# Value projection by seven products for eight, with four key jobs between the second product and the third

**Profile.** How to read it: one execution, slowest core, us unless ns; L and a number is a source line. 1 busy time by engine, 2 the same in 40 slices (tenths; PEclk the granted TensorE clock), 3 DMA queues, 4 the chain that set the end, 5 groups by cost and what they waited for, 6 DMA issues and landing times.

```text
span 574.5 us, 8936 instructions
## 1 busy us (share of the span) xinstructions
PE 566.9 (99%) x2782; PEld 474.9 (83%) x2782; DVE 369.2 (64%) x655; ACT 328.9 (57%) x981; POOL 288.6 (50%) x296
## 2 busy tenths in 40 slices
PE   8999999999999999999999999999999999999997
PEld 6888888888888888888888888888888888878885
DVE  3773120477776778667776876676777667778654
ACT  5345466475757665566656466657665566654421
POOL 1558597664766483446525562636283413534331
PEclk9999999999999999999999999999999999999999
DMA  8978746346533653554446345543643536332301
GB/s 286 337 203 239 260 125 237 92 156 193 154 115 102 200 147 87 149 154 144 112 131 188 112 112 154 155 120 101 199 141 88 150 86 211 76 91 57 111 37 56
DMA packets 78258, 84.28 MB, mean 147 GB/s; under 512 B 8434, under 2 KB 51442, under 8 KB 77956
## 3 DMA queue, kind: packets, MB, share of 16 engines
q1 hardware_dynamic: 78212, 83.72, 49.4%
HBM read 54.33 MB, written 29.36 MB: 146 GB/s over the span
## 4 chain that ended last, share of the span: by engine, by line
PE 93%; DVE 4%; ACT 1%; DMA 1%; issue 1%; POOL 0%; SPq 0%; DVEq 0%; ACTq 0%
PE out_ps L1314 29%; PE score_ps L1288 9%; PE qx_ps L1226 5%; PE qx_ps L1225 5%; PE qx_ps L1224 5%; PE att_ps L1224 4%; PE att_ps L1226 4%; PE att_ps L1225 4%; PE qy_ps L1226 4%; PE qy_ps L1225 4%; PE qy_ps L1224 4%; PE score_ps L1224 2%; PE score_ps L1225 2%; PE score_ps L1226 2%; PE qy_ps L1387 2%; PE out_ps L1226 1%
## 5 line engine op out<-in xcount | busy, mean ns | idle before, releaser
L808 ACT ACTIVATE prob<-score_ps,neg_max 128x128 f32<-128x128 f32 x256 | 90.7, 366 | 132.0 <-DVE neg_max L1049 132.0
L564 POOL TENSOR_TENSOR wq_lo<-sum_q,wq_hi 128x256 fp32r<-128x256 f32 x64 | 53.3, 839 | 116.1 <-ACT wq_hi L711 116.0
L1314 PE MATMUL out_ps<-wo_hi,ot_hi 128*128 128x512 f32 x224 | 87.6, 391 | 0.0
L1314 PE MATMUL out_ps<-wo_hi,ot_lo 128*128 128x512 f32 x224 | 87.4, 390 | 0.0
L1314 PE MATMUL out_ps<-wo_lo,ot_hi 128*128 128x512 f32 x224 | 87.1, 389 | 0.0
L564 POOL TENSOR_TENSOR wq_lo<-raw_q,wq_hi 128x256 fp32r<-128x256 f32 x48 | 42.9, 902 | 34.8 <-ACT wq_hi L711 34.8
L1075 DVE SCALAR_TENSOR_TENSOR ot_lo<-att_ps,bias_v,ot_hi 128x512 fp32r<-128x512 f32 x64 | 47.0, 734 | 13.0 <-ACT ot_hi L821 11.6
L821 ACT ACTIVATE ot_hi<-att_ps,bias_v 128x512 fp32r<-128x512 f32 x64 | 44.9, 701 | 18.2 <-PE att_ps L1226 17.2
L985 DVE TENSOR_TENSOR pt_lo<-pt_raw,pt_hi 128x512 fp32r<-128x512 f32 x58 | 50.4, 868 | 6.0 <-ACT pt_hi L711 5.6
L1224 PE MATMUL qx_ps<-xn_hi,wq_hi 128*128 128x512 f32 x128 | 53.0, 414 | 0.0
L1084 DVE TENSOR_TENSOR y<-out_ps,y 128x512 f32<-128x512 f32 x64 | 43.4, 678 | 13.6 <-PE out_ps L1314 12.6
(11 more groups left out here) (202 smaller groups left out, 1360.7 us busy)
## 6 DMA issues: line engine op xcount, KB each, us to landing
pt_kept<-turned SPq DMA_DIRECT2D x256, 64.0 KB, 1.8
pt_raw<-pt_kept SPq DMA_DIRECT2D x64, 256.0 KB, 2.7
raw_q<-in_wq SPq DMA_DIRECT2D x32, 256.0 KB, 3.6
raw_o<-in_wo SPq DMA_DIRECT2D x32, 256.0 KB, 3.6
v_kept<-vst SPq DMA_DIRECT2D x16, 256.0 KB, 4.1
k_kept<-kst SPq DMA_DIRECT2D x12, 256.0 KB, 3.4
ctx_raw<-in_ctx_t SPq DMA_DIRECT2D x8, 256.0 KB, 5.6
raw_v<-in_wv SPq DMA_DIRECT2D x8, 256.0 KB, 5.0
```

Source lines behind the costliest of these rows:

```text
L564: return nc.gpsimd.tensor_tensor(dst, a, b, ALU.subtract)
L808: last = nc.scalar.activation(prob[:, h, :], score_ps[:, par, h * P:(h + 1) * P], ACT.Exp, bias=neg_max[:, par, h:h + 1], accum_out=exp_su ...
L1314: ins = nc.tensor.matmul(out_ps[:, :], s[:, par, cols], m, start=(h == 0 and i == 0), stop=(h == H - 1 and i == 2))
```

**Timings so far.**

- median of 3 runs: 575.57 us (575.37 to 576.83)
- profiled execution, its span: 576.6 us, 574.5 us
- TensorE matmul busy: 566.9 us (99% of the span), 2782 matmuls
- VectorE, ScalarE, GpSimd busy: 369.2, 328.9, 288.6 us (64%, 57%, 50%)
- TensorE busy from 0 to 10 us: 7.55 of 10 us, granted clock 1.00
- TensorE busy from 10 to 110 us: 100 of 100 us, granted clock 1.00
- first value job: its store by ScalarE begins: 11.53 us
- first query product: its store by ScalarE begins: 87.22 us

**Computes.**

```python
# x, ctx: (8, 128, 512); Wq: (512, 4096); Wkv: (512, 2048); Wo: (4096, 512); 32 query heads, 8 key and value heads of 128
def xattn(query, kv):                       # query = layernorm(x), kv = ctx
    q = (query @ Wq + bq).reshape(B, L, 8, 4, 128)
    k_, v_ = jnp.split(kv @ Wkv + bkv, 2, axis=-1)   # keys and values: 1024 columns each
    k, v = k_.reshape(B, L, 8, 128), v_.reshape(B, L, 8, 128)
    attn = softmax(einsum('blkgd,bmkd->bkglm', q, k) / sqrt(128))
    return einsum('bkglm,bmkd->blkgd', attn, v).reshape(B, L, 4096) @ Wo + bo
x = x + xattn(layernorm(x), ctx)
x = x + ffn(layernorm(x))                   # a base product and four gated low-rank experts
```

**Modification.** The value projection is taken as a product of 2 by 2 blocks: batches 0 to 3 over 4 to 7, the two halves of the 512 inputs, and the two halves of the columns. It is made in seven block products, each over four pairs of batches (six matmuls of 512 columns a pair), from sums of blocks of the context and of the weights. Products 1, 6, 7, 4 add up in the banks that the query products use later, products 2, 5, 3 in the four job banks. The partial results stand in memory that holds the split x (`xn_hi`, `xn_lo`) afterwards. The order of the key jobs is changed, four of them run after product 2, and the order of work on every engine is written anew.

```diff
-JOBS = ([("v", b) for b in range(B)] + [("k", n) for n in range(4)] + ...
-NORMS = {9: (4, 5), 11: (6, 7)}
-SPLITS = {11: 0, 14: 1, 18: 2, 21: 3}
+V_ORDER = [1, 2, 6, 7, 4, 5, 3]
+V_PAIRS = B // 2
+CTX_SUMS = [6, 7, 5, 3]
+K_ORDER = [(0, 0), (1, 0), (0, 1), (1, 1)] + [(g, half) for g in range(2, G) for half in range(2)]
+K_LAST = [K_ORDER.index((g, 1)) for g in range(G)]
+K_BANK = [m % 4 for m in range(12)] + [2, 3, 2, 3]
+EARLY_K = 12
+HIGH_K = {K_LAST[g - 2]: g for g in range(2, G)}
+SPLITS = {4: 0, 5: 1, 7: 2, 8: 3}
...
+        with ExitStack() as values:          # the place of xn_hi and xn_lo
+            raw_v = sb("raw_v", [P, C, 2, HID], within=values)
+            one_ctx, two_wv, sc_hi, sc_lo = ...
+            v_right = sb("v_right", [P, V_PAIRS, HID], within=values)
+            v_lower = sb("v_lower", [P, V_PAIRS, HID], within=values)
...
 # the queue of transfers (SyncE)
+            for w in range(V_PAIRS):
+                spill_first(w)
+            spill_k(0)
+            spill_k(1)
+            for j in range(4, B):
+                load_x(j)
+            spill_k(2)
+            load_wk(4)
+            spill_k(3)
+            load_wk(5)
+            swap_x(0)
+            for w in range(V_PAIRS, 2 * V_PAIRS):
+                spill_first(w)
+            read_x(0)
+            for w in range(V_PAIRS):
+                spill_second(w)
+            swap_x(1)
+            for w in range(V_PAIRS, 2 * V_PAIRS):
+                spill_second(w)
+            read_x(1)
+            for h in range(H):
+                load_q(0, h)
+            for m in range(4, EARLY_K):
+                spill_k(m)
...
 # GpSimd
+            low_k(0)
+            low_k(1)
             for b in range(4, B):
                 ctx_low(b)
+            low_ctx_sum(6)
+            low_ctx_sum(7)
+            low_k(2)
+            low_k(3)
...
             x_low(0)
             x_low(1)
+            sums(0, "a")
             low_k(4)
             x_low(2)
+            x_low(3)
             low_k(5)
...
 # ScalarE
+            def high_v(prod):
+                k = V_ORDER.index(prod)
...
+                act.wait_ge(v_done, V_PAIRS * (k - 1))
+                copy(wv_hi[:, k % 2, :, :], wv_raw[prod]).then_inc(wv_hi_done, 1)
...
             def split_x(i):
...
+                if i == 0:
+                    act.wait_ge(v_done, V_DONE)
+                    act.wait_ge(sum_spilled, 16 * 2 * V_PAIRS)
...
+            high_ctx_sum(6)
+            high_v(6)
+            act.wait_ge(bias_in, 16)
+            store_k(0)
+            high_ctx_sum(7)
+            store_k(1)
+            high_v(7)
+            store_k(2)
+            high_k(2)
+            store_k(3)
+            high_k(3)
...
+            for p in range(V_PAIRS):
+                store_vx(4, p)
+            high_v(3)
+            act.wait_ge(small_in, 5 * 16)
+            for m in range(4, EARLY_K):
+                store_k(m)
+                if m in HIGH_K:
+                    high_k(HIGH_K[m])
+                if m in SPLITS:
+                    split_x(SPLITS[m])
+                    split_sums(SPLITS[m])
...
 # VectorE
+            sum_ctx(5)
+            sum_ctx(6)
+            sum_wv(5)
+            sum_wv(6)
+            sum_ctx(7)
+            low_v(6)
+            store_first(0)
+            sum_wv(7)
+            store_first(1)
+            low_v(7)
+            store_first(2)
+            store_first(3)
+            sum_wv(4)
+            sum_ctx(3)
             selectors()
...
+            add_vy(3, 0)
+            add_vy(3, 1)
+            first_norm(4)
+            add_vy(3, 2)
+            first_norm(5)
+            add_vy(3, 3)
+            first_norm(6)
+            first_norm(7)
+            for i in range(B // 2):
+                x_sums(i)
+                x_sums_low(i)
...
 # TensorE
+            def key_job(m):
+                g, half = K_ORDER[m]
+                if m < 4:
+                    pe.wait_ge(vy_stored, m + 1)
+                elif m < 8:
+                    pe.wait_ge(vy_stored, 2 * V_PAIRS + K_BANK[m] + 1)
+                else:
+                    pe.wait_ge(*job_freed(K_BANK[m], m))
...
+                pe.wait_ge(wk_lo_done, g + 1)
...
+            for prod in V_ORDER:
+                for p in range(V_PAIRS):
+                    value_product(prod, p)
+                if prod == 2:
+                    for m in range(4):
+                        key_job(m)
+            pe.wait_ge(vx_stored, 4 * V_PAIRS)
+            for m in range(4, EARLY_K):
+                key_job(m)
...
```

More of the change, by code:

```diff
@@ L39 @@
 WARM_UP = 8
[L43 to L48, removed]
+V_ORDER = [1, 2, 6, 7, 4, 5, 3]
+V_PAIRS = B // 2
+V_DONE = len(V_ORDER) * V_PAIRS
+CTX_SUMS = [6, 7, 5, 3]
[3 more added lines that the diff above has]
+EARLY_K = 12
+LATE_JOBS = {-3: (12, 13), -2: (14, 15)}
+HIGH_K = {K_LAST[g - 2]: g for g in range(2, G)}
 ROWS = [0, 4, 1, 5, 2, 6, 3, 7]
-NORMS = {9: (4, 5), 11: (6, 7)}
-SPLITS = {11: 0, 14: 1, 18: 2, 21: 3}
-SWAPS, READS = {7: 0, 13: 1}, {9: 0, 17: 1}
+SPLITS = {4: 0, 5: 1, 7: 2, 8: 3}
 FIRST_ORDER = [("a", 1), ("b", 1), ("a", 2), ("b", 2), ("a", 6), ("b", 6), ("a", 7), ("b", 7),
@@ L111, in sem @@
             return stack.enter_context(nc.semaphore(name))
+        with ExitStack() as values:
+            raw_v = sb("raw_v", [P, C, 2, HID], within=values)
+            one_ctx = sb("one_ctx", [P, 2, HALF], within=values)
+            two_wv = sb("two_wv", [P, 2, HID], within=values)
+            sc_hi = sb("sc_hi", [P, 2, 2, HALF], F32R, values)
+            sc_lo = sb("sc_lo", [P, 2, 2, HALF], F32R, values)
+            v_right = sb("v_right", [P, V_PAIRS, HID], within=values)
+            v_lower = sb("v_lower", [P, V_PAIRS, HID], within=values)
         xn_hi = sb("xn_hi", [P, 7, 2, HALF], F32R)
@@ L168, in build @@
             xt_sum = sb("xt_sum", [P, 4, 2, P], within=first)
[L169 to L171 removed]
+            spare = sb("spare", [P, 4 * HID], within=first)
+            wv_hi = sb("wv_hi", [P, 2, 2, HID], F32R, first)
+            wv_lo = sb("wv_lo", [P, 2, 2, HID], F32R, first)
             vst = sb("vst", [P, 3, HID], within=first)
             kst_third = sb("kst_third", [P, HALF], within=first)
+        two_ctx = spare[:, 0:2 * HALF].rearrange("p (c n) -> p c n", c=2)
+        three_ctx = spare[:, 2 * HALF:4 * HALF].rearrange("p (c n) -> p c n", c=2)
+        xt_next = spare[:, :].rearrange("p (a r k i) -> p a r k i", a=H, r=H, k=H)
         wo_hi = sb("wo_hi", [P, H, HID], F32R)
@@ L241, in build @@
         x_in = [sem(f"x_in{j}") for j in range(B)]
-        rawv_in = [sem(f"rawv_in{c}") for c in range(C)]
+        rawv_in, rawv_more = [sem(f"rawv_in{c}") for c in range(C)], [sem(f"rawv_more{i}") for i in range(2)]
         rawk_in = [sem(f"rawk_in{i}") for i in range(2)]
@@ L245, in build @@
         rawo_in = [sem(f"rawo_in{h}") for h in range(H)]
-        v_spilled = [sem(f"v_spilled{i}") for i in range(3)]
+        v_spilled, sum_spilled = [sem(f"v_spilled{i}") for i in range(3)], sem("sum_spilled")
+        first_spilled = sem("first_spilled")
         k_spilled = [sem(f"k_spilled{i}") for i in range(3)]
@@ L288, in build, with job_freed, vx_count, v_spills @@
         block = stack.enter_context(nc.Block())
[L290 to L297, removed]
+        def job_freed(bank, before=len(K_ORDER)):
+            return k_stored, max(m for m in range(before) if K_BANK[m] == bank) + 1
+        def vx_count(prod, p):
+            return V_PAIRS * (1, 6, 7, 4).index(prod) + p + 1
+        def v_spills(i, stored=V_PAIRS):
+            return 16 * len(range(i, stored, 3))
+        def v_products(prod):
+            return V_PAIRS * (V_ORDER.index(prod) + 1)
+        def wv_lows(prod):
+            k = V_ORDER.index(prod)
+            return 2 * k + 2 if k < 2 else k + 3
         def k_buffer(m):
@@ L358, in blocks_of, with ctx_block, by_batch, wv_block @@
             return tile.rearrange("p c (a i) -> p c a i", a=H)
-        xt = [by_head(xt_raw[:, :, j % 4, :, :]) for j in range(B)]
+        xt = [by_head((xt_raw if j < 4 else xt_next)[:, :, j % 4, :, :]) for j in range(B)]
+        def ctx_block(tile, i, j):
+            return tile[:, 4 * i:4 * i + 4, 2 * j:2 * j + 2, :].rearrange("p b c n -> p c b n")
+        def by_batch(tile):
+            return tile.rearrange("p c (b n) -> p c b n", b=V_PAIRS)
+        def wv_block(i, j):
+            return raw_v[:, 2 * i:2 * i + 2, j, :]
+        ctx_sum = {5: one_ctx[:, :, :], 6: two_ctx, 7: three_ctx, 3: two_ctx}
+        wv_raw = {1: wv_block(0, 0), 2: wv_block(1, 0), 6: two_wv[:, :, :], 7: wv_block(0, 1), 4: wv_block(1, 0),
+                  5: wv_block(0, 0), 3: wv_block(1, 1)}
         def heads(pt):
@@ L458, in _ @@
             load_ctx(0)
-            for c in range(C):
-                load_v(0, c)
-            for b in range(1, B):
+            load_v(0, 0)
+            load_v(0, 1)
+            for b in range(1, 4):
+                load_ctx(b)
+            load_v(0, 2)
```

(118 more changed lines are left out.)

188 lines of the change are left out of this document (119 added, 69 removed).

**After the run.** Run time went up by 6.5%.

The kernel became slower: 613.71 us median (611.8 to 614.19, 4 runs) against 576.09 us of the kernel before beside it (575.37 to 576.83, 4 runs), a ratio of 1.0647 (95% interval 1.0618 to 1.0676), or 37.6 us. The profiled execution took 611.8 us, its span is 609.9 us.

The account below looks back on a forecast made before the run. TensorE was taken to bound the kernel before. Savings of 6.8 us against waits of 3, 3.9, 2, 12.8 and 2.6 us gave +17.5, taken as 16.5 for overlap: 592.0 us, range 584.0 to 599.0.

Parts of the forecast that it names:

- The saving: TensorE in the value products: 168 matmuls stand for 192, so 24 fewer, worth 5.4 us.
- The earlier start: First product: it needs two weight chunks instead of four, so it begins about 1.4 us earlier.
- The pauses: New TensorE waits before key jobs 0, 2, 8, 10 and around product 3: 3, 3.9, 12.8, 2.6 and 2 us.
- Before key job 0: Bank of product 2 freed by VectorE behind five sums and a low part, 1.36 us each: about 3 us late.
- before key job 2: VectorE's store comes after product 7's low part, whose high part ScalarE writes after storing key job 1: 3.9 us idle.
- before product 3: Spills of product 4 stand behind the first swap of x, holding up ScalarE and product 3 by about 2 us.
- before key job 10: Key job 10 waits in the same way as key job 8, about 2.6 us.
- The largest pause: Before key job 8: splitting x needs all values spilled, then splits, sums and low parts; 23.7 us against 10.9: 12.8 idle.
- the last one: After long pauses of TensorE: how the granted clock takes them was left open, in the range, without its own term.
- The reserve in the range: Upper end of the forecast, 599.0 us against the likeliest 592.0, with the granted clock's response included as open.
- Subtracting a microsecond for overlap: Sum of saving and waits, +17.5 us, was taken as 16.5 because the estimates of waits overlap somewhat.

**Why the prediction was wrong.**

The direction was right, and the waits were found where the profile had them; the time, forecast as 592.0 us with a range of 584.0 to 599.0, came out at 613.7, far outside. Point by point:

- **The saving (24 matmuls, 5.4 us) was right.** The kernel has 2758 matmuls instead of 2782, and at the full clock their starts stand 0.23 us apart as before.
- **The earlier start (1.4 us) did not come.** The first product began 0.55 us earlier, at 5.68 instead of 6.23, then waited 0.9 us for the second weight chunk; and up to about 11 us the matmuls of both kernels started 0.43 us apart, as at the lower clock level (though the row of the windows gives 1.00 there), so that from then on TensorE was one to two matmuls behind the kernel before, not ahead of it.
- **The pauses were right in place and cause but for one, and too short in sum: 24.3 us forecast, 29.7 measured.** Before key job 0 it was 4.0 us (forecast 3), because VectorE's sums of 1024 columns ahead of it took up to 2.31 us and not 1.36 while GpSimd was at work; before key job 2 it was 3.6 (3.9); before product 3 it was 2.1 (2), and for the reason forecast: ScalarE waited 9.2 us for a spill that stood behind the first swap of x in the queue; before key job 10 it was 2.4 (2.6). A pause of 1.9 us before product 5 was not foreseen: VectorE's norms ran into GpSimd's operations and delayed the low part of the weights.
- **The largest pause, before key job 8, was 15.7 us (forecast 12.8), but it hung on more than the step named.** The prediction had the last spills, then the splits, GpSimd's low part of x, its four sums and the low part of the key weights, one after the other. Two terms of this path were too small: the issues of the four last spills took 4.3 us (forecast 1.7), and GpSimd's sums with their wait took 4.4 (3.3). With the spills taken out of the way of x, by placing these values elsewhere in memory, the split of x began 9.7 us earlier and the time stayed at 613.05 us: the query weights for GpSimd's sums, behind the same swap in the one queue, landed no earlier. With the key weights moved ahead of x the pause went away, but 9.1 us of waiting came back before the first query product, where x itself is needed, and 3.5 before key job 11: 610.57 us.
- **The step that failed outright is the last one, which left the clock after a pause "in the range".** A pause costs twice: after most of them the granted clock was at its lower level (0.59 from 24 to 28 us, 0.50 from 92 to 104, 0.57 from 62 to 66), and the matmuls behind it started 0.43 us apart. Up to the first query product 35 more matmuls ran so than before, and together they took 6.8 us more than at the full clock. With TensorE kept busy in five of the pauses by matmuls whose results nobody reads, the slow ones behind these five fell from 31 to 9, though the time fell only 2.8 us, to 610.92, since the other engines set when the next stage could begin. The reserve in the range, 7 us above the likeliest time, was used up by this one term, and the errors of the other terms lay on the same side: 5.7 us more of waits, 1.4 us of an earlier start that did not come, 1.0 us taken off for overlap and 3.5 us of restarts that no term had.
- **Subtracting a microsecond for overlap was wrong too.** The pauses followed one another on one engine and added up.

The sum as measured, up to the first query product, in profiled executions: 5.4 us saved; 30.6 us of waits in place of 0.6; 6.8 us of slow matmuls; the difference to the 34.9 us by which that product moved, 3.5 us, is in the starts just behind each pause, which stand further apart than the clock's level alone makes them (0.56 us behind the longest), and in starts 0.233 instead of 0.227 us apart in the products from sums.

**The main cause:** TensorE waits 30.6 us where it waited 0.6. The pauses before key jobs 0 and 2, 7.6 us, come from the order of VectorE's list; the largest, 15.7 us, comes because the change puts the preparation of x, and with it the query weights and the low parts of the key weights, behind the end of the value products, by the memory they share and by the order of the lists of VectorE, ScalarE, GpSimd and the transfer queue. In the kernel before, the split of x began at 44.8 us and was spread under the jobs up to 81 us, and TensorE did not pause there. Its first row on ScalarE and its last on GpSimd:

```profile
44.80 1.04 ACT L711 ACTIVATE xn_hi<-xt_raw 128x256 fp32r<-128x256 f32 x3 [2.13 <-DMA xt_raw<-x_kept]
...
78.69 2.38 POOL L564 TENSOR_TENSOR xn_lo<-xt_sum,xn_hi 128x1024 fp32r<-128x1024 f32 x1
```

After the change it began at 90.4, with four key jobs (10.9 us) before it and four after as the only cover, and TensorE stood still for 15.7 us at once and 30.6 us in all, at a lower clock behind most pauses. Moving only the work on x forward gave 10.3 us back (603.40 us); draining the banks of product 2 earlier gave 7.0 us back (606.74 us). Both of these and the key weights ahead of x gave 12.7 us together (601.00 us), less than the two alone would add up to: x still needs 20.5 us in four rounds from its first split, and there the split began at 84.4 us instead of 77.6, because it stood behind the key weights on ScalarE. What stays open is the rest, 25 us: that it would go if the split came first again, if x had memory of its own and if its rounds had a second buffer of sums is argued from the traces, and not shown by a run.

**What to carry to other kernels.**

When matmuls are taken out of a stage that also covers other work, list what ran under them and ask what covers it now; here 5.4 us of TensorE were saved, and splits of x that had been spread under 36 us of jobs lost that cover. Where several lists wait behind one event, undoing one of them can show little: follow every engine's list to the first consumer, and not only to the first pause. Price a pause of a few microseconds above its length, for the matmuls behind it may run at half the clock.

**What was not expected of the hardware.**

- VectorE and GpSimd slow each other. The kernel before shows it too: two sums of x that took 0.76 us at 66.22 took 2.31 at 71.95, beside GpSimd. In the changed kernel a sum of 1024 columns on VectorE took 1.22 us alone and 2.13 to 2.31 us beside GpSimd; GpSimd's low part of 512 columns took 1.98 us each in a row of four instead of 1.27 in the kernel before; a norm of 0.55 us took 2.62. The Trainium skill, in "SBUF — State Buffer", section "SBUF: two separate sides", states that GpSimd and some of VectorE's operations share a pair of ports under an exclusive lock, held for a whole instruction, while the other waits; the trace agrees, in this pair of rows of VectorE and GpSimd after, which end at 53.27 and 52.98 us, the norm 0.29 us after the GpSimd operation:

```profile
50.65 2.62 DVE L1178 TENSOR_SCALAR raw_q<-y,mean_rstd 128x512 f32<-128x512 f32 x1
...
50.49 2.49 POOL L642 TENSOR_TENSOR sc_lo<-one_ctx,sc_hi 128x1024 fp32r<-128x1024 f32 x1 [4.25 <-ACT sc_hi L794]
```

- A short pause does not always bring the lower clock: after the one of 2.1 us before product 3 the starts stayed 0.23 us apart, in the changed kernel; after that of 1.9 us before product 5 they went to 0.43 only 1.5 us later, at 62.25 us.
- A single transfer can land much later than its median says. In the changed kernel a spill of keys issued at 91.67 us landed at about 99.1, 7.4 us later, with the DMA engines 98% busy from 92 to 96 us; the page has a median of 3.4 us for these spills.
